# Eight mask products per chunk move from GpSimd to ScalarE in a fused Mamba-2 and expert kernel, with the order of all five queues rewritten

## What was changed

`masked_da` moves from GpSimd to ScalarE: one multiplication over 128x1024 elements becomes eight activations of 128x128 with a scale for each partition. The place of nearly every step in the five lists is new. On ScalarE the first three chunks' products stand behind `take_yt(i, 2)` and the z activations, the fourth between the exponentials of the next period. On VectorE `softplus_rest`, which makes `da`, comes later, and the mixing of chunks is spread among the tiles. TensorE's list is cut at another place and has the parts of a tile in a more regular sequence, with the tiles' steps about where they stood against the pair's. The order of `add_out` and `scatter` against each other on GpSimd stays nearly as it was. No other function is changed.

```diff
@@ -419,12 +416,6 @@
                                         in0=xdt[:, c % 2, :, :].rearrange("p k (h d) -> p (k h) d", h=NH),
                                         in1=wide(fade[:, c * J:(c + 1) * J], HD),
                                         op=ALU.mult).then_inc(xdecay_ready, 1)
-
-            def masked_da(f, c):
-                pool.wait_ge(da_ready, f + 1)
-                wait(pool, seg_psum, J * (f - 1) + 2 * c + 2)
-                nc.gpsimd.tensor_tensor(out=mda[:, c, :, :], in0=upto[:, :].unsqueeze(1).to_broadcast([P, 2 * NH, P]),
-                                        in1=wide(da[:, c * J:(c + 1) * J], P), op=ALU.mult).then_inc(mda_ready, 1)
 
             def scatter(p, q):
                 pool.wait_ge(payload_ready, p + 1)
@@ -467,44 +458,32 @@
                                             xs[:, t % XSR, c, 0:D], None, compute_op=ALU.add).then_inc(added[t % 2], 16)
 
             for i in range(-2, 13):
-                if is_pair(i):
-                    weight_by_dt(i, 1)
-                    weight_by_decay(i, 1)
-                if is_tile(PT * i - 27):
-                    add_out(PT * i - 27)
                 if is_pair(i - 2):
                     scatter(i - 2, 7)
                 if is_tile(PT * i - 26):
                     add_out(PT * i - 26)
-                if is_pair(i):
-                    weight_by_dt(i, 2)
                 if is_pair(i + 2):
                     power_norm1(i + 2)
                 if is_pair(i):
+                    weight_by_dt(i, 2)
                     weight_by_decay(i, 2)
                 if is_tile(PT * i - 25):
                     add_out(PT * i - 25)
-                if is_pair(i):
-                    weight_by_dt(i, 3)
                 if is_tile(PT * i - 24):
                     add_out(PT * i - 24)
-                if is_pair(i + 1):
-                    masked_da(i + 1, 0)
-                    masked_da(i + 1, 1)
                 if is_pair(i - 1):
                     scatter(i - 1, 0)
+                if is_pair(i):
+                    weight_by_dt(i, 3)
+                if is_pair(i - 1):
                     scatter(i - 1, 1)
                 if is_tile(PT * i - 23):
                     add_out(PT * i - 23)
                 if is_pair(i - 1):
                     scatter(i - 1, 2)
                     scatter(i - 1, 3)
-                if is_pair(i + 1):
-                    masked_da(i + 1, 2)
                 if is_tile(PT * i - 22):
                     add_out(PT * i - 22)
-                if is_pair(i + 1):
-                    masked_da(i + 1, 3)
                 if is_pair(i - 1):
                     second_weight(i - 1)
                     scatter(i - 1, 4)
@@ -516,14 +495,18 @@
                     scatter(i - 1, 5)
                 if is_tile(PT * i - 20):
                     add_out(PT * i - 20)
-                if is_pair(i + 1):
-                    weight_by_dt(i + 1, 0)
-                if is_pair(i):
-                    power_norm2(i)
                 if is_pair(i - 1):
                     scatter(i - 1, 6)
-                if is_pair(i + 1):
+                if is_pair(i):
+                    power_norm2(i)
+                if is_pair(i + 1):
+                    weight_by_dt(i + 1, 0)
                     weight_by_decay(i + 1, 0)
+                if is_tile(PT * i - 19):
+                    add_out(PT * i - 19)
+                if is_pair(i + 1):
+                    weight_by_dt(i + 1, 1)
+                    weight_by_decay(i + 1, 1)
 
         @block.scalar
         def _(act):
@@ -640,6 +623,13 @@
                 nc.scalar.activation(decay[:, m // 2, m % 2, :, :].rearrange("p h t -> p (h t)"), (YA, YB)[m % 2][:, :],
                                      ACT.Exp).then_inc(decayed, 1)
 
+            def masked_da(f, c):
+                act.wait_ge(da_ready, f + 1)
+                wait(act, seg_psum, J * (f - 1) + 2 * c + 2)
+                for n in range(J):
+                    last = nc.scalar.activation(mda[:, c, n, :], upto, ACT.Copy, scale=da[:, c * J + n:c * J + n + 1])
+                last.then_inc(mda_ready, 1)
+
             def softplus_exp(f):
                 act.wait_ge(neg_abs_ready, f + 1)
                 wait(act, da_ready, f)
@@ -679,12 +669,37 @@
             modulations()
 
             for i in range(-2, 13):
+                if is_pair(i):
+                    decay_exp(i, 0)
+                    decay_exp(i, 1)
+                    masked_da(i, 3)
+                    decay_exp(i, 2)
+                    decay_exp(i, 3)
+                    decay_exp(i, 4)
+                if is_tile(PT * i - 25):
+                    expert_input(PT * i - 25)
+                if is_pair(i):
+                    decay_exp(i, 5)
+                    take_tokens(i, 0)
+                    edge_exp(i)
+                    decay_exp(i, 6)
+                    decay_exp(i, 7)
+                    weight_by_d(i, 0)
...
-                if is_pair(i + 1):
-                    z_silu(i + 1, 0)
-                if is_pair(i):
-                    squares(i, 1)
+                    take_yt(i, 2)
+                    squares(i, 2)
+                if is_pair(i + 1):
+                    masked_da(i + 1, 0)
+                if is_tile(PT * i - 19):
+                    expert_input(PT * i - 19)
+                if is_pair(i + 1):
+                    masked_da(i + 1, 1)
+                    conv_first(i + 1, 6)
+                    conv_silu(i + 1, 2)
                 if is_tile(PT * i - 20):
                     expert_silu(PT * i - 20)
...
                     squares(i, 3)
@@ -754,40 +774,16 @@
                     take_yt(i, 3)
                 if is_pair(i + 1):
                     z_silu(i + 1, 2)
+                    masked_da(i + 1, 2)
+                    z_silu(i + 1, 3)
                 if is_tile(PT * i - 19):
                     expert_silu(PT * i - 19)
                 if is_pair(i + 1):
-                    z_silu(i + 1, 3)
                     conv_silu(i + 1, 3)
                 if is_pair(i + 2):
                     modulate1(i + 2)
-                if is_pair(i + 1):
-                    decay_exp(i + 1, 0)
-                    decay_exp(i + 1, 1)
-                    decay_exp(i + 1, 2)
                 if is_tile(PT * i - 18):
                     expert_input(PT * i - 18)
-                if is_pair(i + 1):
-                    decay_exp(i + 1, 3)
-                    edge_exp(i + 1)
-                    decay_exp(i + 1, 4)
-                    take_tokens(i + 1, 0)
-                    decay_exp(i + 1, 5)
-                    decay_exp(i + 1, 6)
-                if is_tile(PT * i - 17):
-                    expert_input(PT * i - 17)
-                if is_pair(i + 1):
-                    weight_by_d(i + 1, 0)
-                    decay_exp(i + 1, 7)
-                if is_tile(PT * i - 18):
-                    expert_silu(PT * i - 18)
-                if is_pair(i + 1):
-                    take_tokens(i + 1, 1)
-                if is_pair(i):
-                    normalise2(i)
-                if is_pair(i + 1):
-                    take_tokens(i + 1, 2)
-                    take_tokens(i + 1, 3)
...
@@ vector @@
+                    expert_out(PT * i - 19)
+                if is_pair(i + 1):
+                    keep_fade(i + 1)
+                if is_pair(i):
+                    shift_norm2(i)
                 if is_pair(i + 1):
                     masked_g(i + 1)
-                if is_pair(i):
-                    shift_norm2(i)
-                if is_pair(i + 1):
-                    keep_fade(i + 1)
                     mix_chunk(i + 1, 0)
+                if is_tile(PT * i - 18):
+                    expert_hidden(PT * i - 18)
+                if is_pair(i + 1):
                     mix_chunk(i + 1, 1)
+                if is_pair(i + 2):
+                    softplus_exponent(i + 2)
+                if is_pair(i + 1):
+                    y_chunk(i + 1, 0)
+                    next_state(i + 1, 0)
                     mix_chunk(i + 1, 2)
                 if is_tile(PT * i - 18):
-                    expert_hidden(PT * i - 18)
-                if is_pair(i + 2):
-                    softplus_exponent(i + 2)
-                if is_tile(PT * i - 19):
-                    expert_out(PT * i - 19)
+                    expert_out(PT * i - 18)
+                if is_pair(i + 1):
+                    mix_chunk(i + 1, 3)
+                if is_tile(PT * i - 17):
+                    expert_hidden(PT * i - 17)
+                if is_pair(i + 1):
+                    next_state(i + 1, 1)
+                if 0 < i + 3 < NP:
+                    moments1(i + 3)
...
@@ tensor, the begin of the new list @@
+            for i in range(-2, 12):
+                if is_pair(i):
+                    turn_y(i, 1)
                 if is_tile(PT * i - 21):
                     expert_turn(PT * i - 21)
-                if is_pair(i + 1):
-                    project_in(i + 1, 3)
```

(180 more changed lines are left out.)

197 lines of the change are left out of this document (47 added, 150 removed).

## What the kernel has to compute

```python
h = _layernorm(x) * (1 + ca) + sa
x = x + ga * mamba2(h)          # projections, convolution of 4 taps, silu, scan over 512 steps, gate, norm
h = _layernorm(x) * (1 + cb) + sb
x = x + gb * moe(h)             # top 2 of 8 experts: silu(g) * v, then down, weighted sum

dt = softplus(dt + dt_bias)     # the step size of each token and head
A = -exp(A_log)
dA = exp(dt * A)
h_t = h_{t-1} * dA_t + dt_t * x_t (outer) B_t      # state, 4 heads of 64 x 128
y_t = h_t C_t
```

## Baseline

| | |
|---|---|
| time, median of 3 | 853.99 us (852.27 to 855.02) |
| span of the profiled execution | 851.0 us |
| PE busy | 689.8 us (81%) |
| DVE busy | 608.2 us (71%) |
| POOL busy | 543.4 us (64%) |
| ACT busy | 447.5 us (53%) |

### Profiler output for the unedited kernel

The page is one execution under the profiler, slowest core; times in us unless marked ns, Lnnn a source line. Parts: engine busy times, 40 slices in busy tenths (PEclk is TensorE's granted clock), DMA queues, the critical chain, the costliest instruction groups (busy, mean ns, idle before and its releaser), DMA issues. The chain is left out here.

```text
span 851.0 us, 13516 instructions
## 1 busy us (share of the span) xinstructions
PE 689.8 (81%) x3713; PEld 528.2 (62%) x3713; DVE 608.2 (71%) x1640; ACT 447.5 (53%) x967; POOL 543.4 (64%) x398
## 2 busy tenths in 40 slices
PE   3687897788788899979998999799993865577883
PEld 3255665567467677857786778567882744355662
DVE  2839969988987998999879987998673364122331
ACT  3665666565675677648755776376532321121230
POOL 1414333746547587867867788678678587537775
PEclk9798799798798999989989999899997798697997
DMA  5000001112114544554465345534755677757882
GB/s 185 12 1 0 1 26 38 50 51 63 44 49 123 137 117 95 135 129 111 95 162 117 91 112 113 145 69 112 175 132 126 169 174 163 169 130 149 202 180 26
DMA packets 81273, 88.85 MB, mean 104 GB/s; under 512 B 7360, under 2 KB 67696, under 8 KB 81200
## 3 DMA queue, kind: packets, MB, share of 16 engines
q1 hardware_dynamic: 54528, 61.37, 25.4%
q0 software_dynamic: 26672, 26.62, 17.4%
HBM read 54.50 MB, written 33.46 MB: 103 GB/s over the span
## 5 line engine op out<-in xcount | busy, mean ns | idle before, releaser
L466 POOL DMA_INDIRECT out<-xs x142 | 228.7, 1611 | 115.4 <-issue 53.3
L436 POOL DMA_INDIRECT rows<-payload,pos x128 | 133.3, 1041 | 46.4 <-issue 30.9
L884 DVE SCALAR_TENSOR_TENSOR xbc<-T,table,xbc 128x511 f32<-128x511 f32 (+2 forms) x192 | 141.7, 746 | 7.6 <-ACT xbc L616 3.0
L1459 PE MATMUL FX<-wt,hid 128*128 128x128 f32 x568 | 89.7, 305 | 19.6 <-DVE hid L1129 19.5
L658 ACT ACTIVATE sg<-FG,wt 128x256 f32<-128x256 f32 x142 | 59.3, 470 | 83.2 <-PE FG L1446 83.1
L1137 DVE SCALAR_TENSOR_TENSOR xs<-FX,xs 128x128 f32<-128x128 f32 x142 | 43.0, 344 | 80.7 <-PE FX L1459 80.7
L1459 PEld LDWEIGHTS FX<-wt,hid 128*128 128x128 f32 x568 | 75.3, 207 | 29.7 <-DVE hid L1129 22.5
L1446 PE MATMUL FV<-xt,wt 128*128 128x256 f32 x284 | 81.7, 414 | 12.6 <-DVE hid L1129 12.4
L1129 DVE SCALAR_TENSOR_TENSOR hid<-FV,wt,sg 128x256 f32<-128x256 f32 x142 | 61.9, 477 | 41.8 <-ACT sg L658 26.2
L665 ACT ACTIVATE xt<-FX 128x256 f32<-128x256 f32 x71 | 27.2, 382 | 116.2 <-PE FX L1436 114.4
L1446 PE MATMUL FG<-xt,wt 128*128 128x256 f32 x284 | 78.7, 402 | 6.6 <-DMA wt<-in_wt 6.0
(11 more groups left out here) (207 smaller groups left out, 1397.8 us busy)
## 6 DMA issues: line engine op xcount, KB each, us to landing
wt<-in_wt SPq DMA_DIRECT2D x71, 386.0 KB, 4.4
xs<-rows SPq DMA_DIRECT2D x71, 258.0 KB, 3.6
x<-in_x SPq DMA_DIRECT2D x8, 512.0 KB, 3.8
out<-x SPq DMA_DIRECT2D x8, 512.0 KB, 3.7
out<-xs POOLq DMA_INDIRECT x142, 4.1
rows<-pad SPq DMA_DIRECT2D x8, 258.0 KB, 4.1
rows<-payload,pos POOLq DMA_INDIRECT x128
gate_a<-gates SPq DMA_DIRECT2D x8, 128.0 KB, 4.2
```

Source lines behind the costliest of these rows:

```text
L436: pool.indirect_dma_start(d["rows"], bass.IndirectOffsetOnAxis(ap=pos[:, k, n:n + 1], axis=0), payload[:, n, :], None).then_inc(scattered, 16)
L466: pool.indirect_dma_start(d["out"], bass.IndirectOffsetOnAxis(ap=xs[:, t % XSR, c, PAY - 1:PAY].bitcast(U32), axis=0), xs[:, t % XSR, c, 0 ...
L884: last = nc.vector.scalar_tensor_tensor(out=xbc[:, t, k, tap:L], in0=T[:, k, 0:L - tap], scalar=w, in1=xbc[:, t, k, tap:L], op0=ALU.mult, ...
L1459: last = nc.tensor.matmul(FX[:, TR + c * D:TR + (c + 1) * D], hid[:, t % 2, f, c * P:(c + 1) * P], wt[:, t % WR, DOWN + f * D:DOWN + (f + ...
```

## On the chip

Change in run time: -2.9%.

The changed kernel takes 829.98 us (826.16 to 832.36, 4 runs) against 853.13 us (851.83 to 855.02) of the kernel before: the ratio is 0.9705, with a 95% interval of 0.9662 to 0.9748. The forecast was 844 us with a range of 828 to 857, so the direction was right and the gain, 23 us, more than twice the 10 us forecast.

What follows compares the result with a forecast made beforehand. VectorE and TensorE, both busy 93 to 94% while pairs and tiles run together, were taken as leaders, the end as unchanged. From 854 us, less 8 (stretching) and 3 (tile order), plus 1 (start), came 844 us, range 828 to 857.

Steps and rivals of the forecast that it cites:

- the end behind the last pair: After the last pair, 231 us mostly filled by GpSimd's adds with their issue and landing; claimed to stay as it is.
- the pair stage: Where pairs and tiles run together; claimed as the only source of gain, by an earlier last pair.
- the start: First pair's chain, with 12.6 us instead of 8.1 us of mask products; claimed to lose a microsecond or so.
- the stretching term: VectorE's instructions lengthened by GpSimd working on SBUF: 42 us in all, 13 us less after the move, 8 us counted.
- TensorE's busy share: TensorE, busy 93 to 94% while pairs and tiles run together, claimed equally full, so 8 us of VectorE's relief counted.
- the rival: ScalarE's list, 12.6 us longer per pair, makes TensorE wait; 3 us per pair not hidden, about 868 us; slower 0.18.
- the move's cost on ScalarE: ScalarE's load rises from 68 to about 84 of 100 us, still below the two leaders; no cost in the sum.
- The orders: More regular tile order where TensorE waits for `hid`; claimed it may give 3 us more.
- The share of busy work by a count: ScalarE's 256 added activations at 393 ns each, claimed to add about 101 us, 12.6 us per pair.

## Looking back

### Why the prediction had the direction right and the size wrong

**What bounds it, and where the gain can come from.** The prediction said that VectorE and TensorE lead while pairs and tiles run together, and that the end behind the last pair stays as it is, so that the gain must be in the pair stage. The traces bear this out in the main: the seven periods between the first and the last pair shrank from 534.6 to 504.5 us, while the start lost 3.8 us (the prediction allowed about 1 us) and the end 5.8 us (it allowed nothing).

**The main cause.** GpSimd's mask products, which read two operands from SBUF, held up VectorE's instructions beside them until they ended, and with them the kernel. The proof is in pairs of kernels in which GpSimd works equally long at the same places. In the kernel before, fills of the same length instead of the products (the mask times the step sizes left out) took 829.2 us instead of 856.9 us, with all lists untouched and VectorE busy 579.0 instead of 608.2 us. In the changed kernel, 28 extra products took it to 861.3 us, and fills in their places to 835.4 us, with VectorE busy 594.8 and 568.5 us. So the stretching by these products cost some 26 to 28 us at these places (23 us for the second pair by its ratios to the kernel before), and the change removes it. A third pair gives less: with the new orders and the work on GpSimd behind the fourth scatter, fills took 847.2 us and products 855.7 us, 8.6 us for 30.7 us of VectorE's time. What an unstretched VectorE is worth so depends on the lists around it. The new orders were needed too: the move without them took 867.8 us, as ScalarE's new work cost more there than VectorE gained.

**The step that failed: the size of the stretching term.** The prediction estimated 42 us of stretching, gave mask products a third of it by their share of GpSimd's arithmetic (13 us; a third is 14), and counted 8 us because TensorE was equally full. VectorE's busy time fell by 48.8 us where the prediction had 13. The trace of before has 57.7 us of stretching, and 32.4 us of it, more than half, lies beside mask products: they last 1.9 to 2.5 us, half of them stand in pairs, and they lie next to VectorE's chain of short instructions that sort the tokens, where one of 0.17 us lasted 4.98 us. Another 25.1 us lay beside GpSimd's other tensor work, above all the weighting by dt and decay; that this would fall too stood at nothing in the prediction. With the move alone 29.0 us of stretching were left, and the new orders took most of it (8.6 us left). The largest part of that is `mix_chunk`, VectorE's multiplication by the decays, which no longer stands beside the weighting: it took 1588 ns on average with the move alone and 1218 ns in the changed kernel.

**TensorE's busy share was not a bound.** The prediction read TensorE as 93% busy in one stretch of 100 us and therefore counted 8 of the 13 us. Between 200 and 560 us TensorE was busy 324.7 of 360 us before, which is 90%, and after 339.2 us, in which it did 1967 matmuls instead of 1838, 7% more. It had room in two ways: 14.6 us of waiting for VectorE's `hid`, the hidden values of a tile, vanished, and the mean granted clock in that stretch rose from 0.94 to 0.98 of 2.4 GHz. No fixed factor leads from VectorE's time to the kernel's. It was 27.8 us for 29.2 us in the old lists, 26 us for 26.3 us in the changed kernel with and without extra products, 8.6 us for 30.7 us in the new lists with the work on GpSimd, and 23 us for 48.8 us in the change as a whole, which also loads ScalarE.

**ScalarE's products: the rival was real, in the old lists.** The prediction put the move's cost on ScalarE at nothing, since 84 of 100 us is below the leaders, and named 3 us per pair not hidden as the way to a slower time. In the old lists the move alone took 867.8 us, 13 us slower than before, though VectorE's busy time fell by 28 us; against the 829.2 us with fills on GpSimd and ScalarE as before, the products cost about 39 us, 5 us per pair. TensorE waited 11.3 us between 200 and 560 us for z activations, which stand behind the products in ScalarE's list, and 3.9 us in the changed kernel. But setting three of the four products earlier in the old list left the time at 866.8 us and TensorE waiting 10.7 us for the z activations. A load below the leaders' share did not mean that the work was free; which step of ScalarE's list, or its load as a whole, makes it dear in the old lists stays open.

**The orders.** The prediction gave them 3 us. Alone, with the products still on GpSimd, they gave nothing (855.7 us); with the move they are worth some 38 us (867.8 to 830.0 us). Two things come with them: the stretching beside the weighting falls by 20 us, and TensorE waits less behind ScalarE. How much each is worth, and which of the five lists does it, was not tried. GpSimd's list in the new orders is itself tight: copying every second scatter cost some 44 us, and whether by the list's length or by the added DMA traffic stays open.

**The share of busy work by a count.** 256 products at 393 ns were put at 101 us; they took 77.7 us, as neighbours overlap, by 92 to 135 ns and 102 as a rule. The Trainium skill, page "ScalarE: Activation LUTs", section "What ACT_TABLE_LOAD costs", says that activations back to back overlap by about 93 ns; the trace has 92 ns at the least and some 10 ns more as a rule.

### What to carry to other kernels

Look in the source view for VectorE lines whose longest time is far above their median, and lay GpSimd's tensor instructions beside them in the timeline: each waits for the other's instruction to end, and the loss is set by where the instructions meet, not by GpSimd's share of the work. A fill of the same length in place of the suspected product is a cheap test that leaves the engine's time and order as they are; it removes most of the waiting, not all. What the relief is worth in time has to be measured in the lists at hand: some 30 us less of VectorE's busy time gave 28 us in one order and 9 us in another. When work moves to an engine with idle time, its lists have to take it in: here the same move was 13 us slower in the old lists and 23 us faster in lists made for it, and an earlier place for the moved work alone changed nothing.

### What the hardware showed that was not expected

A VectorE instruction of 0.17 us was held for 4.98 us, to the end of the second of two GpSimd products back to back; in four other places of the same trace a waiting VectorE instruction ended 0.15 us after the first product and so did get in between. GpSimd's fills (0.95 us for 1024 elements a partition at their shortest) did not hold the multiplication with two SBUF operands (at most 694 ns), while products at the same place held it for 3.54 us; but they held VectorE's instructions of 128x8 with one SBUF operand, one of 0.17 us for up to 1.79 us. GpSimd's indirect DMAs alone hardly stretched VectorE: 56 more of them took its busy time from 559.4 to 565.8 us.
